# Edge loop of a graph attention kernel: an item's weighted sums ahead of the next item's scores

## The chip, the cores and the metric

The kernel runs on one core of one Trainium2 chip. The metric is the device time in microseconds (us) of one execution; lower is better. The engines of the core are TensorE (PE in the profile, its weight loads PEld), VectorE (DVE), ScalarE (ACT), GpSimd (POOL) and SyncE (SP, which here only issues DMAs).

## The reference

Two stages over 6250 nodes with 256 features: graph attention over 106250 edges (sorted by target), and a mixture of eight experts, of which each node uses two. Cut to what matters:

```
q = tanh(xn @ Wq + bq)          # 25 columns, xn = layernorm(x)
k = xn @ Wk + bk
w = sum(q[src] * k[dst]) / 5    # one score for each edge
ew = exp(w - max over the edges of the same dst)
gnn[dst] = sum(ew * xn[src]) / sum(ew)
x = x + gnn
x = x + sum over the two best experts of weight * (gelu(xn2 @ W1 + b1) @ W2 + b2)
```

## The kernel before

**Stages.** A first stage (to about 94 us) makes the rows xn, k, q of every node and stores them in DRAM. The edge loop (about 94 to 1181 us) does the attention. The expert stage (to the end) works through blocks of 256 tokens.

**The edge loop.** Its unit is the item: two groups of 512 edges, each group with targets in 64 neighbouring nodes. There are 106 items, numbered a = 0 to 105. For each item:

- GpSimd issues eight indirect DMAs (`gather`, L600), each of which brings 128 source rows into one of four slots of `arena_a`. Before item a's first gather it waits until the sums of item a-4 are made (`s_pv`).
- ScalarE copies the q columns out of the landed slot (`copy_q`, L1437). TensorE transposes them (`q_transposes`, L1678), ScalarE copies the result (`copy_qT`, L1442) and the keys of the targets (`copy_keys_of`, L1431). TensorE makes the scores (`scores`, L1687).
- VectorE adds the mask and takes each target's running maximum (`maximum`, L956, then L963), builds the mask of the next item (`edge_mask`, L935) and fetches its old maximum (`old_maximum`, L948). The running maximum is kept online: `alpha` rescales what was summed before.
- ScalarE takes the exponential (`exponentials`, L1446, L1447). TensorE transposes it (`prob_transposes`, L1694), ScalarE copies that (`copy_probs`, L1452), TensorE makes the weighted sums of the gathered rows (`sums`, L1702, 16 matmuls of 64 x 257 into one of two banks), and VectorE adds them to `acc` (`add_sums`, L974).

**What sets the order.** Every engine works through its own program in order; each of them is written by hand as a software pipeline, a turn of which is called item a. TensorE's turn is q transposes of a, probability transposes of a-1, scores of a, sums of a-1. ScalarE's is copy_q of a, exponentials of a-1, keys of a, copy_qT of a, copy_probs of a-1. VectorE's is maximum of a, mask and old maximum of a+1, add_sums of a-1. Four turns (j = 0 to 3, items 4k+2 to 4k+5) are a `quad`, the body of a loop. The turns of TensorE before:

```
q_transposes(number(a + 1))
prob_transposes((a - 1) % 2, number(a))
scores(number(a + 1))
sums((a - 1) % 2, (a - 1) % XSLOTS, number(a), number(a))
```

**Chunk work.** The nodes are cut into seven chunks. For six of them, inside the loop, one quad carries `ends` and the one after it `routes`. With `ends`, VectorE runs `finished` (L1033 to L1058: the chunk's residual and second layer norm) at j = 0, TensorE and ScalarE their parts of it after turn j = 1, and VectorE `logits_of` (L1073) in turn j = 1. With `routes`, VectorE runs `route` (L1093 to L1165: the choice of experts and the token lists) at j = 1, and TensorE its part (`positions`, L1770 and L1772, `products`, L1779) after turn j = 2. The seventh chunk follows the loop.

**After the loop**, TensorE makes the last item's probability transposes and sums, and then starts the expert blocks (L1803 their transposes, L1813 the hidden layer, L1822 the output layer).

Of the kernel before, what the change touches and what calls it, by code (L numbers as in the profile page):

```python
# [62 lines left out]
XSLOTS = 4  # L63
# [33 lines left out]
def build(nc, x, src, dst, Wq, bq, Wk, bk, gamma, beta, Wr, br, W1, b1, W2, b2, out):  # L97
    ctx = ExitStack()
    with ctx:
# [277 lines left out]
        def counter(eng, k):  # L377

            known = {}

            def number(a, times=1):
                if (a, times) not in known:
                    known[a, times] = times * (4 * k + a) if isinstance(k, int) else eng.to_reg(k * (4 * times) + a * times)
                return known[a, times]
            return number
# [305 lines left out]
        def _(v):  # L691
# [244 lines left out]
                                          -BIG, ALU.not_equal, ALU.mult)  # L936
                ins.then_inc(s_mask, 1)

            def old_maximum(b, tiles, a, number):

                if a > 0:
                    v.wait_ge(s_ms, number(a))
                    v.sem_inc(tk_v, 1)
                if a > 1:
                    v.wait_ge(s_al, number(a - 1))
                    v.sem_inc(tk_v, 1)
                for r in range(4):
                    ins = v.tensor_copy(nmo[quarters[r], b:b + 1], nm_all[quarters[r], bass.ds(tiles(r // 2, a)[r % 2], 1)])  # L948
                ins.then_inc(s_om, 1)

            def maximum(b, tiles, a, number):

                v.wait_ge(s_om, number(a + 1))
                v.wait_ge(s_sc, number(a + 1))
                v.sem_inc(tk_v, 1)
                v.tensor_tensor_reduce(out=sc[:, b, :].rearrange("p (j n) -> p j n", j=G), in0=score_banks[:, :, :],  # L956
                                       in1=mask[:, b, :].rearrange("p (j n) -> p j n", j=G), scale=-1.0 / DK,
                                       scalar=nmo[:, b:b + 1], op0=ALU.add, op1=ALU.min,
                                       accum_out=nbias[:, b:b + 1]).then_inc(s_nb, 1)
                v.wait_ge(s_nb, number(a + 1))  # L960
                v.sem_inc(tk_v, 1)
                for r in range(4):
                    ins = v.tensor_copy(nm_all[quarters[r], bass.ds(tiles(r // 2, a)[r % 2], 1)], nbias[quarters[r], b:b + 1])  # L963
                ins.then_inc(s_ms, 1)

            def add_sums(b, tiles, a, made, before):

                v.wait_ge(s_acc, before)
                v.wait_ge(s_pv, made)
                v.sem_inc(tk_v, 1)  # L970
                for r in range(4):
                    rows_of = quarters[r]
                    mine = acc[rows_of, bass.ds(tiles(r // 2, a)[r % 2], 1), 0:W1COLS].rearrange("p o d -> p (o d)")
                    ins = v.scalar_tensor_tensor(out=mine, in0=mine, scalar=alpha[rows_of, b:b + 1],  # L974
                                                 in1=sums_bank[b][rows_of, 0:W1COLS], op0=ALU.mult, op1=ALU.add)
                ins.then_inc(s_acc, 1)

            number = counter(v, 0)
            window, tiles, _ = item_reader(v, 0)
# [2 lines left out]
                return v.value_load(item_words[0:1, bass.ds(x * (ITEMS // 2) + a // 2, 1)], min_val=0, max_val=2 ** 31 - 1)  # L982

            edge_mask(0, 0, window, 0, 32)
            old_maximum(0, tiles, 0, number)
            maximum(0, tiles, 0, number)
            edge_mask(1, 1, window, 1, 32)
            old_maximum(1, tiles, 1, number)
            maximum(1, tiles, 1, number)
            edge_mask(0, 2, window, 2, 32)  # L990
            carried = {("word", x): v.alloc_register(f"next_word_{x}") for x in range(2)}
# [3 lines left out]
            def carry_first():  # L995
                for x in range(2):
                    v.reg_mov(carried["word", x], word(x, PEEL))
                    for a in (PEEL - 1, PEEL):
                        for h in range(2):
                            v.reg_mov(carried[a, x, h], tiles(x, a)[h])  # L1000

            carry_first()
            old_maximum(0, tiles, 2, number)
            add_sums(0, tiles, 0, XSLOTS + 1, 2)
            def quad(k, ends=None, routes=None):

                number = counter(v, k)
                window, tiles, carry = item_reader(v, k, carried)
                for j in range(4):
                    a = PEEL + j  # L1010
                    maximum(a % 2, tiles, a, number)
                    if ends is not None and j == 1:
                        logits_of(ends)
                    edge_mask((a + 1) % 2, (a + 1) % XSLOTS, window, a + 1, v.to_reg(k * 32 + 32 * ((a + 1) // XSLOTS + 1)))
                    old_maximum((a + 1) % 2, tiles, a + 1, number)
                    for x in range(2):
                        if j < 3:
                            window(x, a + 2)
                    if j == 3:
                        carry(a + 1)  # L1020
                    add_sums((a - 1) % 2, tiles, a - 1, number(a + XSLOTS), number(a + 1))
                    if ends is not None and j == 0:
                        v.wait_ge(s_acc, number(a + 2))
                        v.sem_inc(tk_v, 1)
                        finished(ends)
                    if routes is not None and j == 1:
                        route(routes)
# [169 lines left out]
            _, tiles, _ = item_reader(v, n_quads)  # L1197
# [127 lines left out]
        def _(a):  # L1325
# [91 lines left out]
            _, tiles, group = item_reader(a, 0)  # L1417
# [10 lines left out]
            def copy_keys_of(tiles, a_):  # L1428
                for r in range(4):
                    cols = slice(r * BLK, (r + 1) * BLK)  # L1430
                    ins = nc.scalar.copy(kts[:, cols], kT3[:, bass.ds(tiles(r // 2, a_)[r % 2], 1), cols].rearrange("p o n -> p (o n)"))  # L1431
                ins.then_inc(s_kts, 1)
# [7 lines left out]
            def copy_qT(done):  # L1440
                a.wait_ge(s_qt, done)
                nc.scalar.copy(qT[:, :, :].rearrange("p x n -> p (x n)"), pb[0][:, 0:2 * P]).then_inc(s_qTs, 1)  # L1442
# [7 lines left out]
            def copy_probs(b, done):  # L1450
                a.wait_ge(s_pt, done)
                nc.scalar.copy(probT[:, b, :], pb[2][:, :]).then_inc(s_pts, 1)  # L1452

            def item(tiles, a_, number, landed, between=None):
                copy_q(a_ % XSLOTS, landed)
                for x in range(2):
                    tiles(x, a_)
                exponentials((a_ - 1) % 2, number(a_))
                copy_keys_of(tiles, a_)
                copy_qT(number(a_ + 1))  # L1460
                copy_probs((a_ - 1) % 2, number(a_))
                if between is not None:
                    between()

            number = counter(a, 0)
# [129 lines left out]
        def _(pe):  # L1595
# [85 lines left out]
            def scores(done):  # L1681
                pe.wait_ge(s_kts, done)
                pe.wait_ge(s_qTs, done)
                for x_ in range(2):
                    for j in range(G):
                        band = slice(j * BAND, j * BAND + S)
                        last = mm(score_banks[HP * x_:HP * x_ + HP, j, :], kts[band, HP * x_:HP * x_ + HP], qT[band, x_, :],  # L1687
                                  start=True, stop=True)
                last.then_inc(s_sc, 1)

            def prob_transposes(b, done):
                pe.wait_ge(s_p, done)
                for j in range(G):
                    last = nc.tensor.transpose(pb[2][:, j * P:(j + 1) * P], sc[:, b, j * P:(j + 1) * P], ident[:, :])  # L1694
                last.then_inc(s_pt, 1)

            def sums(b, s, done, added):
                pe.wait_ge(s_pts, done)
                pe.wait_ge(s_acc, added)
                for j in range(G):  # L1700
                    for x_ in range(2):
                        last = mm(sums_bank[b][HP * x_:HP * x_ + HP, 0:W1COLS],  # L1702
                                  probT[:, b, j * P + HP * x_:j * P + HP * x_ + HP],
                                  xg[:, (s * 2 + x_) * G + j, 0:W1COLS], start=j == 0, stop=j == G - 1)
                last.then_inc(s_pv, 1)

            def item(a, number, between=None):
                q_transposes(number(a + 1))
                prob_transposes((a - 1) % 2, number(a))
                scores(number(a + 1))  # L1710
                sums((a - 1) % 2, (a - 1) % XSLOTS, number(a), number(a))
                if between is not None:
                    between()

# [6 lines left out]
            number = counter(pe, 0)  # L1721
# [173 lines left out]
```

## Time and profile before

| | |
|---|---|
| median of 3 runs | 1599.56 us (1598.74 to 1606.3) |
| the profiled execution, its own time | 1599.46 us |
| span of its profile | 1597.3 us |
| mean granted TensorE clock | 0.76 of full speed |
| busy: TensorE, weight loads, VectorE, ScalarE, GpSimd | 1126.9, 757.0, 841.1, 497.3, 1116.5 us |
| edge loop, first gather to the end of the last sums | 93.8 to 1181.4 us |

All numbers of the trace are us from the start of the span. "Idle before, releaser" in a row is how long the engine had been idle when the instruction began, and what is taken to have ended it; "issue" is an idle time that no semaphore of the profile explains.

### The profile page before, as it was taken

The numbers are of one execution on the slowest core, as the hardware profiler recorded it, in microseconds if no ns is written. First come the engines' busy times: TensorE is split into PE (matmuls) and PEld (weight loads), VectorE is DVE, ScalarE is ACT, GpSimd is POOL, SyncE is SP. The second block draws the span as 40 slices with busy tenths as digits, with TensorE's granted clock in tenths as the row PEclk, the third lists the DMA queues.
The fourth block names the chain that finished last, engine by engine and source line by source line (L and its number), as shares of the span: only waits on it lengthen the run. The fifth ranks groups of instructions, "written<-read, shape, count | busy, mean of one in ns | idle before, by whom it ended". The sixth has DMA issues, their size and how long they took to land.

```text
span 1597.3 us, 30435 instructions
## 1 busy us (share of the span) xinstructions
PE 1126.9 (71%) x6718; PEld 757.0 (47%) x6719; DVE 841.1 (53%) x3277; ACT 497.3 (31%) x1477; POOL 1116.5 (70%) x1111
## 2 busy tenths in 40 slices
PE   5825555666566665656665657566678999999997
PEld 5712222433243333324332333233256888888886
DVE  7724444567456755655665566555676333333332
ACT  3532222222223223222322222223243334343432
POOL 3247777777777777777777777777734776767765
PEclk9856666677667667666666676766779999999999
DMA  9474544556455655744574457445753554555544
GB/s 205 112 172 129 129 127 128 143 155 157 128 134 154 167 130 146 175 128 127 153 174 129 126 153 174 128 127 151 176 157 70 102 98 72 101 97 99 96 73 63
DMA packets 155652, 210.18 MB, mean 132 GB/s; under 512 B 59525, under 2 KB 122461, under 8 KB 155430
## 3 DMA queue, kind: packets, MB, share of 16 engines
q0 software_dynamic: 61360, 151.84, 40.3%
q1 hardware_dynamic: 74921, 40.52, 10.7%
q10 hardware_dynamic: 19278, 16.96, 4.3%
q14 instruction: 81, 0.66, 0.1%
q8 instruction: 12, 0.20, 0.1%
HBM read 174.36 MB, written 34.41 MB: 131 GB/s over the span
## 4 chain that ended last, share of the span: by engine, by line
POOL 37%; PE 30%; issue 18%; DMA 5%; DVE 4%; ACT 2%; ACTq 1%; SPq 1%; DVEq 1%; POOLq 1%
POOL arena_a L600 37%; PE pb L1813 10%; PE pb L1822 10%; PE pb L1702 4%; DMA arena_a<-rows_dram,idx 3%; PE pb L1803 1%; PE pb L1694 1%; ACT arena_b L1446 1%; ACTq L337 1%; DMA acc<-in_x_dram 1%; PE pb L1626 1%; PE pb L1687 1%; DVE st L720 1%; PE pb L1779 0%; DVE acc L730 0%
## 5 line engine op out<-in xcount | busy, mean ns | idle before, releaser
L600 POOL DMA_INDIRECT arena_a<-rows_dram,idx x848 | 816.1, 962 | 279.6 <-issue 251.6
L1702 PE MATMUL pb<-arena_a,arena_b 128*64 128x257 f32 x1696 | 343.6, 576 | 2.1 <-ACT arena_b L1452 0.7
L974 DVE SCALAR_TENSOR_TENSOR acc<-acc,alpha,pb 32x257 f32 x424 | 203.4, 480 | 111.0 <-issue 94.3
L1678 PE MATMUL pb<-ident,qs 128*128 128x128 f32 x212 | 61.2, 382 | 260.0 <-ACT qs L1437 257.8
L1702 PEld LDWEIGHTS pb<-arena_a,arena_b 128*64 128x64 f32 x1696 | 168.7, 208 | 150.6 <-issue 101.8
L1437 ACT COPY qs<-arena_a 128x200 f32<-128x200 f32 x106 | 38.9, 367 | 571.6 <-DMA arena_a<-rows_dram,idx 539.6
L956 DVE CUSTOM_DVE_ANT_0 arena_b<-pb,mask,nmo 128x512 f32<-128x512 f32 x106 | 79.6, 751 | 239.0 <-issue 219.5
L644 POOL DMA_INDIRECT out_dram<-arena_a,tokB x104 | 166.1, 1597 | 44.4 <-issue 27.9
L1694 PE MATMUL pb<-ident,arena_b 128*128 128x128 f32 x424 | 107.6, 402 | 124.5 <-ACT arena_b L1446 122.3
L1813 PE MATMUL pb<-arena_a,arena_b 128*128 128x256 f32 x832 | 190.5, 382 | 1.2 <-ACT arena_a L1550 1.2
L1822 PE MATMUL pb<-arena_b,arena_a 128*128 128x256 f32 x832 | 188.7, 380 | 0.6 <-DVE arena_a L1222 0.6
L1678 PEld LDWEIGHTS pb<-ident,qs 128*128 128x128 f32 x212 | 27.2, 176 | 316.3 <-ACT qs L1437 306.9
L1813 PEld LDWEIGHTS pb<-arena_a,arena_b 128*128 128x128 f32 x832 | 158.8, 192 | 23.5 <-issue 1.4
L1561 ACT ACTIVATE arena_a<-pb,b1e 128x256 f32<-128x256 f32 x208 | 98.6, 474 | 219.5 <-PE pb L1813 219.5
L1822 PEld LDWEIGHTS pb<-arena_b,arena_a 128*128 128x128 f32 x832 | 154.4, 191 | 19.7 <-DVE arena_a L1222 0.8
L1222 DVE TENSOR_TENSOR arena_a<-pb,arena_b 128x256 f32<-128x256 f32 x104 | 43.9, 424 | 204.2 <-PE pb L1822 204.0
L623 POOL DMA_INDIRECT arena_a<-xn_dram,gidx x100 | 99.6, 996 | 66.4 <-PE pb L1803 44.5
L1694 PEld LDWEIGHTS pb<-ident,arena_b 128*128 128x128 f32 x424 | 69.1, 200 | 158.9 <-ACT arena_b L1446 154.8
L1446 ACT ACTIVATE arena_b<-arena_b,nbias 128x512 f32<-128x512 f32 x106 | 76.5, 721 | 134.3 <-issue 65.9
L935 DVE TENSOR_SCALAR mask<-arena_b,win_node 64x512 bf16<-64x512 int16 x214 | 81.8, 382 | 16.4 <-issue 12.0
L1687 PE MATMUL pb<-qT,kts 25*64 25x128 f32 x1696 | 75.2, 426 | 7.6 <-ACT qT L1442 6.6
L963 DVE COPY nm_all<-nbias 32x1 f32 x424 | 61.5, 145 | 22.0 <-DVE nbias L956 6.1
(236 smaller groups left out, 1208.0 us busy)
## 6 DMA issues: line engine op xcount, KB each, us to landing
arena_a<-rows_dram,idx POOLq DMA_INDIRECT x848
arena_b<-dst_dram SPq DMA_DIRECT2D x210, 64.0 KB
arena_b<-in_L_ffn_W_dram SPq DMA_DIRECT2D x16, 512.0 KB, 4.9
rows_dram<-acc SPq DMA_DIRECT2D x12, 493.5 KB, 5.7
acc<-in_x_dram SPq DMA_DIRECT2D x13, 448.0 KB, 14.8
xn_dram<-arena_a ACTq DMA_DIRECT2D x6, 910.0 KB, 7.0
out_dram<-arena_a ACTq DMA_DIRECT2D x12, 448.0 KB
idx<-srccol SPq DMA_DIRECT2D x214, 2.0 KB
```

What stands on the lines that cost most here:

```text
L600: g.indirect_dma_start(out=xg[:, (s * 2 + x_) * G + j, :], out_offset=None, in_=rows_dram[:, :], in_offset=bass.IndirectOffsetOnAxis(ap=id ...
L623: g.indirect_dma_start(out=xrows[:, k, :], out_offset=None, in_=xn_dram[0:rows_there, :], in_offset=bass.IndirectOffsetOnAxis(ap=columns[: ...
L644: g.indirect_dma_start(out=out[:, :], in_=ybuf[:, k, :], in_offset=None, out_offset=bass.IndirectOffsetOnAxis(ap=tokB[:, k:k + 1], axis=0) ...
L974: ins = v.scalar_tensor_tensor(out=mine, in0=mine, scalar=alpha[rows_of, b:b + 1], in1=sums_bank[b][rows_of, 0:W1COLS], op0=ALU.mult, op1= ...
L1446: nc.scalar.activation(sc[:, b, :], sc[:, b, :], ACT.Exp, bias=nbias[:, b:b + 1], scale=-1.0).then_inc(s_p, 1)
L1561: nc.scalar.activation(hT[:, m, :], banks[m][:, 0:ST], ACT.Gelu, bias=b1e[:, m:m + 1]).then_inc(b_g, 1)
L1678: last = nc.tensor.transpose(pb[0][:, x_ * P:(x_ + 1) * P], qs[:, x_, :, :].rearrange("p j s -> p (j s)"), ident[:, :])
L1687: last = mm(score_banks[HP * x_:HP * x_ + HP, j, :], kts[band, HP * x_:HP * x_ + HP], qT[band, x_, :], start=True, stop=True)
L1694: last = nc.tensor.transpose(pb[2][:, j * P:(j + 1) * P], sc[:, b, j * P:(j + 1) * P], ident[:, :])
L1702: last = mm(sums_bank[b][HP * x_:HP * x_ + HP, 0:W1COLS], probT[:, b, j * P + HP * x_:j * P + HP * x_ + HP], xg[:, (s * 2 + x_) * G + j, 0 ...
L1813: last = mm(banks[m][:, 0:ST], w1s[:, b, c, m * P:(m + 1) * P], xT[:, c, :], start=c == 0, stop=c == 1, skip_group_check=True)
L1822: last = mm(pb[3 + k2][:, 0:D], hT[:, c, k2 * P:(k2 + 1) * P], w2s[:, b, c, :], start=c == 0, stop=c == 3)
```

## The change

In each turn TensorE makes the sums of a-1 before the scores of a. ScalarE copies the probabilities of a-1 before q of a. VectorE does `add_sums` of a-1 before `maximum` of a, where it stood after the old maximum of a+1. `old_maximum` gets the name `take_maximum`; this alters nothing. The first two items are written out by hand and follow the same order.

```diff
@@ VectorE, items 0 to 2
             edge_mask(0, 0, window, 0, 32)
-            old_maximum(0, tiles, 0, number)
+            take_maximum(0, tiles, 0, number)
             maximum(0, tiles, 0, number)
             edge_mask(1, 1, window, 1, 32)
-            old_maximum(1, tiles, 1, number)
+            take_maximum(1, tiles, 1, number)
+            add_sums(0, tiles, 0, XSLOTS + 1, 2)
             maximum(1, tiles, 1, number)
             edge_mask(0, 2, window, 2, 32)
...
             carry_first()
-            old_maximum(0, tiles, 2, number)
-            add_sums(0, tiles, 0, XSLOTS + 1, 2)
+            take_maximum(0, tiles, 2, number)
@@ VectorE, quad
                 for j in range(4):
                     a = PEEL + j
+                    add_sums((a - 1) % 2, tiles, a - 1, number(a + XSLOTS), number(a + 1))
                     maximum(a % 2, tiles, a, number)
                     if ends is not None and j == 1:
                         logits_of(ends)
                     edge_mask((a + 1) % 2, (a + 1) % XSLOTS, window, a + 1, v.to_reg(k * 32 + 32 * ((a + 1) // XSLOTS + 1)))
-                    old_maximum((a + 1) % 2, tiles, a + 1, number)
+                    take_maximum((a + 1) % 2, tiles, a + 1, number)
                     for x in range(2):
                         if j < 3:
                             window(x, a + 2)
                     if j == 3:
                         carry(a + 1)
-                    add_sums((a - 1) % 2, tiles, a - 1, number(a + XSLOTS), number(a + 1))
                     if ends is not None and j == 0:
@@ ScalarE, item
                 copy_keys_of(tiles, a_)
+                copy_probs((a_ - 1) % 2, number(a_))
                 copy_qT(number(a_ + 1))
-                copy_probs((a_ - 1) % 2, number(a_))
@@ TensorE, item
                 prob_transposes((a - 1) % 2, number(a))
+                sums((a - 1) % 2, (a - 1) % XSLOTS, number(a), number(a))
                 scores(number(a + 1))
-                sums((a - 1) % 2, (a - 1) % XSLOTS, number(a), number(a))
```

**TensorE, the loop over quads.** The first two turns of the body. L1678 are the q transposes, L1694 the probability transposes, L1687 the scores, L1702 the sums; before:

```order
L1678 MATMUL pb<-ident,qs 128x128 x2
L383 REGISTER_ALU
L1694 MATMUL pb<-ident,arena_b 128x128 x4
L1687 MATMUL pb<-qT,kts 64x128 x8
L1702 MATMUL pb<-arena_a,arena_b 64x257 x8
L383 REGISTER_ALU
L1678 MATMUL pb<-ident,qs 128x128 x2
```

And of the change:

```order
L1678 MATMUL pb<-ident,qs 128x128 x2
L383 REGISTER_ALU
L1694 MATMUL pb<-ident,arena_b 128x128 x4
L1702 MATMUL pb<-arena_a,arena_b 64x257 x8
L1687 MATMUL pb<-qT,kts 64x128 x8
L383 REGISTER_ALU
L1678 MATMUL pb<-ident,qs 128x128 x2
```

Only the sums and the scores have changed places.

**VectorE, the end of `route` in the quad with routes.** L1161 to L1165 are its last three instructions, L974 is `add_sums`, L956 `maximum`; before:

```order
L1161 TENSOR_SCALAR xnT<-pb,arena_b 128x408
L1162 TENSOR_TENSOR ltok<-ltok,pb 128x408
L1165 TENSOR_TENSOR ltok<-ltok,xnT 128x408
L383 REGISTER_ALU
L956 ISA arena_b,nbias<-pb,mask,nmo 128x512
```

And of the change:

```order
L1161 TENSOR_SCALAR xnT<-pb,arena_b 128x408
L1162 TENSOR_TENSOR ltok<-ltok,pb 128x408
L1165 TENSOR_TENSOR ltok<-ltok,xnT 128x408
L383 ISA
L974 ISA
L974 SCALAR_TENSOR_TENSOR acc<-acc,alpha,pb 32x257
```

Between `route` and the maximum of the next item there are now the four instructions of `add_sums`; before, they stood ahead of `route`.

## Rows read from the trace of the kernel before

**Rows 1.** Waits of GpSimd: engine, line, releaser: us in total, times, longest.

```profile
POOL arena_a L600 <- issue: 251.6, 826, 0.3
POOL arena_a L600 <- PE pb L1702: 6.4, 21, 0.3
```

**Rows 2.** Line L600, the gathers: ns min/median/max, first and last start.

```profile
L600 POOL DMA_INDIRECT arena_a<-rows_dram,idx x848: 950/957/1137, 93.8 to 1166.9; - x170
```

**Rows 3.** Timeline, items 52 to 54: start us, us, engine, line [idle before].

```profile
651.49 0.74 DVE L956 CUSTOM_DVE_ANT_0 arena_b<-pb,mask,nmo 128x512 f32<-128x512 f32 x1
...
652.28 0.72 ACT L1446 ACTIVATE arena_b<-arena_b,nbias 128x512 f32<-128x512 f32 x1 [4.14 <-DVE nbias L956]
...
653.05 1.12 PE L1694 MATMUL pb<-ident,arena_b 128*128 128x128 f32 x4 [3.18 <-ACT arena_b L1446]
...
654.10 0.73 PE L1687 MATMUL pb<-qT,kts 25*64 25x128 f32 x16
654.21 0.59 ACT L1452 COPY arena_b<-pb 128x512 f32<-128x512 f32 x1 [0.29 <-PE pb L1694]
654.85 3.69 PE L1702 MATMUL pb<-arena_a,arena_b 128*64 128x257 f32 x16
...
655.88 1.97 DVE L974 SCALAR_TENSOR_TENSOR acc<-acc,alpha,pb 32x257 f32 x4 [1.48 <-issue]
...
657.88 0.75 DVE L956 CUSTOM_DVE_ANT_0 arena_b<-pb,mask,nmo 128x512 f32<-128x512 f32 x1
...
667.24 0.75 DVE L956 CUSTOM_DVE_ANT_0 arena_b<-pb,mask,nmo 128x512 f32<-128x512 f32 x1 [4.30 <-issue]
```

**Rows 4.** Timeline: the sums of item 18, the first gather of item 22.

```profile
300.56 3.69 PE L1702 MATMUL pb<-arena_a,arena_b 128*64 128x257 f32 x16
...
316.30 0.95 POOL L600 DMA_INDIRECT arena_a<-rows_dram,idx  x1 [0.30 <-issue]
```

**Rows 5.** Line L1033, the first instruction of `finished`.

```profile
L1033 DVE RECIPROCAL rl<-acc x7: 201/201/202, 299.2 to 1185.1; 128x7 f32 x6, 128x7 f32<-128x7 f32 x1
```

**Rows 6.** Timeline, quad with ends: maximum 34, add_sums 33, `finished`, sums 35.

```profile
454.09 0.75 DVE L956 CUSTOM_DVE_ANT_0 arena_b<-pb,mask,nmo 128x512 f32<-128x512 f32 x1 [6.19 <-issue]
...
459.23 1.96 DVE L974 SCALAR_TENSOR_TENSOR acc<-acc,alpha,pb 32x257 f32 x4 [1.80 <-issue]
...
461.45 0.20 DVE L1033 RECIPROCAL rl<-acc 128x7 f32 x1 [0.27 <-DVE acc L974]
...
482.33 3.53 PE L1702 MATMUL pb<-arena_a,arena_b 128*64 128x257 f32 x16
```

**Rows 7.** Timeline, quad with routes: sums 51, and `route` after TensorE's positions.

```profile
636.41 3.29 PE L1702 MATMUL pb<-arena_a,arena_b 128*64 128x257 f32 x16
...
640.03 0.22 DVE L1127 TENSOR_TENSOR slotv<-pb,ebase 128x56 f32<-128x56 f32 x1 [2.71 <-issue]
```

**Rows 8.** Windows: us, busy PE, PEld, DVE, ACT, POOL, granted clock, DMA.

```profile
654.85:658.50 3.65, 3.65 (x16) 1.71 (x16) 2.54 (x5) 0.00 (x0) 2.73 (x4) 0.50 0.49 124
1163.92:1165.88 1.96, 1.95 (x23) 1.05 (x16) 1.88 (x5) 0.00 (x0) 1.35 (x3) 1.00 0.66 142
```

**Rows 9.** Line L1702, all sums: ns min/median/max; and its group on the page.

```profile
L1702 PE MATMUL pb<-arena_a,arena_b x1696: 377/635/691, 119.9 to 1181.0; 128*64 128x257 f32 x189
...
L1702 PE MATMUL pb<-arena_a,arena_b 128*64 128x257 f32 x1696 | 343.6, 576 | 2.1 <-ACT arena_b L1452 0.7
```

**Rows 10.** Timeline, the last items: sums 104, maximum 105, transposes 105, add_sums 104, sums 105.

```profile
1174.11 3.69 PE L1702 MATMUL pb<-arena_a,arena_b 128*64 128x257 f32 x16
...
1174.35 0.75 DVE L956 CUSTOM_DVE_ANT_0 arena_b<-pb,mask,nmo 128x512 f32<-128x512 f32 x1 [2.01 <-issue]
...
1177.73 0.99 PE L1694 MATMUL pb<-ident,arena_b 128*128 128x128 f32 x4
1178.05 1.96 DVE L974 SCALAR_TENSOR_TENSOR acc<-acc,alpha,pb 32x257 f32 x4 [0.78 <-PE pb L1702]
...
1179.40 1.96 PE L1702 MATMUL pb<-arena_a,arena_b 128*64 128x257 f32 x16 [0.68 <-ACT arena_b L1452]
```

More of the change, by code:

```diff
@@ L937, in edge_mask, with take_maximum @@
                 ins.then_inc(s_mask, 1)
-            def old_maximum(b, tiles, a, number):
+            def take_maximum(b, tiles, a, number):
                 if a > 0:
```

## The prediction

> **What bounds the kernel now.** I looked first at the waits of GpSimd, then at the line of the gathers. GpSimd hardly waits: before 826 of the 848 gathers it is idle for at most 0.3 us, and before 21 more, where TensorE's sums end that idle time, it is no longer either [rows 1]. The gathers start from 93.8 to 1166.9 us, 1073.1 / 847 = 1.267 us apart, and the median takes 0.957 [rows 2]: they are issued back to back through the whole loop. So the edge loop is bound by GpSimd at 8 x 1.267 = **10.13 us an item**, and TensorE, VectorE and ScalarE work behind it with slack. The slack has one place: item a's gathers wait for the sums of a-4. The sums of item 18 end at 300.56 + 3.69 = 304.25, and item 22's gather starts at 316.30 [rows 4]: 12.0 us. A faster order of TensorE can gain nothing there. The question is whether the new order can still keep up.
>
> **The chain from one maximum to the next.** At TensorE's lower clock, from the starts of one item [rows 3]: maximum to exponential 652.28 - 651.49 = 0.79, to the transposes 0.77, to copy_probs 1.16, to the sums 654.85 - 654.21 = 0.64, the sums 3.69. Together 7.05 us from a maximum's start to the end of its sums. Then add_sums: its start is 0.25 after the sums' end (1178.05 against 1174.11 + 3.69 [rows 10]), and the next maximum starts 657.88 - 655.88 = 2.00 later [rows 3].
>
> Before, this is no loop. The scores of a+1 stand ahead of the sums of a, and the maximum of a+1 ahead of add_sums of a: item 105's maximum starts at 1174.35, while item 104's sums have just begun (1174.11) [rows 10].
>
> With the change it is one. TensorE makes the scores of a+1 (0.73 [rows 3]) after the sums of a, beside add_sums; VectorE must finish add_sums of a before the maximum of a+1; and the exponential, transposes and sums of a+1 need that maximum. One turn cannot be shorter than 7.05 + 0.25 + 2.00 = **9.30 us**, against 10.13 of GpSimd. In a plain stretch this fits: the exponential waits for the next item's copy_q anyway, and nothing moves. But an item that has fallen behind wins back only 10.13 - 9.30 = 0.83 us a turn.
>
> **Where items fall behind.** Twice per chunk, six chunks, VectorE does a long piece of chunk work. I take the interval from the end of one item's sums to the end of the next one's.
>
> - `finished`: after the maximum of 34 come the rest of its turn and then `finished`. The old maximum is taken by 459.23 - 1.80 = 457.43, and the loads after it last 1.80 (the idle time ahead of add_sums), so `finished` would start 459.23 - 454.09 = 5.14 after the maximum. From its start to the end of the sums of 35 it is 482.33 + 3.53 - 461.45 = 24.41 [rows 6]; add_sums of 34, now between `finished` and the maximum of 35, hides behind ScalarE's and TensorE's part of `finished`. Interval: 5.14 + 24.41 - 7.05 = **22.5 us**.
> - `route`: its second part waits for TensorE's positions, 640.03 - (636.41 + 3.29) = 0.33 after the sums of 51 [rows 7]; now the scores of 52 (0.73) come between. From there to the maximum of 52 it is 651.49 - 640.03 = 11.46 [rows 3, 7], then add_sums of 51, which stood ahead of `route`, 2.00, then 7.05. Interval: 0.33 + 0.73 + 11.46 + 2.00 + 7.05 = **21.6 us**.
>
> Each is 12.4 or 11.4 us over GpSimd's 10.13, against a slack of 12.0 that only grows by 0.83 a turn. `finished` first runs at item 18 (299.2 us [rows 5]); it takes all the slack. Four ordinary turns on, `route` finds 3 us and stalls the gathers for 8; the next `finished` is six or ten turns on and finds at most 8 of the 12.4. Once behind, the loop stays behind: it goes at the chain's pace from item 18 to 105.
>
> **The sum.** From the sums of 18 to those of 105 there are 87 intervals: 6 x 22.5 + 6 x 21.6 + 75 x 9.30 = 135.0 + 129.6 + 697.5 = 962.1 us. Item 18's sums are not moved (304.25), so the last sums end at 1266.4 instead of 1179.40 + 1.96 = 1181.36 [rows 10]: **+85.0**. The expert stage behind them is not touched and is bound by TensorE; I cost it at nothing, as all of it starts from TensorE's last sums.
>
> **TensorE's clock.** This is the term with two ends. The sums take 3.69 at a granted clock of 0.50 (the 1.2 GHz level) and 1.96 at 1.00 (2.4 GHz) [rows 8]. A matmul of them has a median of 635 ns, a least of 377 and a mean of 576 [rows 9], so about (635 - 576) / (635 - 377) = 23% of this work ran at the upper level. If that stayed, a turn would lose 0.23 x 1.73 = 0.4, and 75 turns 30 us; if none did, nothing. Now TensorE's work ahead of the sums is shorter: transposes, then 0.64 us of nothing, where the scores joined them without a gap. I take a third of the share, 8%: 75 x 0.08 x 1.73 = 10.4 us. So +85.0 - 10.4 = **+74.6**, and 1599.46 (the profiled execution's own time, 0.1 under the median of the runs) gives **1674 us**.
> The Trainium skill, "TensorE: Matmul & The Clock Gate", Part 1, says that the throttled clock is the default and that activity releases it; by that alone, with idle time ahead of each burst and another after it, I would put the share near nothing, and the sum would be 1684.
>
> **What else moves.** ScalarE's copy_probs goes ahead of copy_qT: 0.59 us of copy later for q, hidden behind the sums of 3.69, which now precede the scores. Without that cover it would cost 0.6 a turn. No DMA is moved. On SP, the load of targets of a+2 waits for the mask of a, which comes 2 to 5 us later and is needed two turns (20 us) on. At a quad's start VectorE has a loop overhead, 4.30 us of idle time ahead of the maximum of item 54, whose scores were long there [rows 3]. It stood between add_sums and maximum and now precedes add_sums, beside the 7.05 + 0.25 = 7.3 us in which the sums come; from the maximum, 457.43 - 454.09 = 3.34 of work [rows 6] and 4.30 just fill them. Bounds: 0 to 1 us in each of some 25 quads; I take 0.
>
> **Rivals.**
> - *The clock rises in the backlog.* If half of the sums ran at the upper level, the turn would be 9.30 - 0.87 = 8.4, and 1.7 us would come back per turn: 7 over the four turns between the two pieces, all or nearly all over six or ten. Each chunk then stalls 11.4 - 7 = 4.4, six of them 26, and the last backlog with the tail adds some 10: about 1636. For it: items that worked off a backlog before had some fast sums, and 23% overall [rows 9]. Against: there the scores joined the sums.
> - *GpSimd stays the bound* (not slower). The place is the slack of 12.0 us [rows 4] against the excess of the chunk pieces. If these cost VectorE's order 4 us less than I work out (under 8 of excess each), they fit within the slack and what the turns give back (3.3 and 5 to 8.3), and no gather waits. What is left is the tail: the maximum of 105 waits for add_sums of 104, until 1178.05 + 2.00 = 1180.05, its transposes start 1.56 later, at 1181.61 instead of 1177.73 [rows 10]: +3.9, 1603.4. For it: 827 of 848 gathers show no tie to the sums. Against: both intervals are added up from rows of this trace, and even now they nearly fill the slack.
> The Trainium skill, "Perfetto Trace Analysis", section "Identifying the Most-Contended Engine", has one improve the engine with the highest occupancy; by that rule GpSimd is the edge loop's, its work is unchanged, and this rival's time would follow.
> - *Faster.* Slots come free before the gathers ask for them already; all that is above their median and its 0.3 us of idle time is 848 x (1.267 - 0.957 - 0.30) = 8 us, 1591 [rows 1, 2]. Nothing in the rows promises it.
>
> **How the numbers follow.** The forecast, chain-bound from item 18 on: 0.75, 1674. The clock rises: 0.12, 1636. GpSimd stays the bound: 0.09, 1603. Faster: 0.02. Beyond 1695, with the loop overhead in the chain: 0.02. The low end takes in the clock rival, 1632; the high end is 1599.5 + 85 and 10 for intervals that are a little longer, 1695. The measurement tells from no change what is over 0.5%, 8 us: faster 0.02, same 0.09, slower 0.89.
>
> **What would show it.** Right: the gathers' last start near 1250 instead of 1166.9; GpSimd idle for tens of us in total, released by L1702, in pieces of some 2 to 8 us, two for each chunk, four items behind its two pieces of chunk work; in a backlog L956 starting right behind L974, and sums 9.3 us apart; idle time of L1694 ended by the exponential; L956 of item 52 behind L974. The expert stage as long as before (416 us from the last sums). Wrong: gathers still 1.267 us apart to the end (then the intervals were too long), or sums of 1.96 us in the backlog (then the clock).

## The result, and the profile after

The changed kernel takes 1683.31 us (median of 10 runs, 1680.19 to 1690.37) against 1601.36 for the kernel before (10 runs): ratio 1.0515, 95% interval 1.0493 to 1.0537, about +82 us. The profiled executions have spans of 1679.8 and 1597.3 us, 82.5 apart.

First the engines, from the page of the changed kernel: busy us (share of the span) x instructions.

```profile
PE 1169.7 (70%) x6718; PEld 778.3 (46%) x6719; DVE 840.1 (50%) x3277; ACT 495.2 (29%) x1477; POOL 1113.5 (66%) x1111
```

Every engine has as many instructions as before. TensorE is busy 43 us longer with the same ones, at a mean granted clock of 0.719 against 0.759; the others are no busier than before, GpSimd even 3 us less. So, but for that clock, the time is in waiting. The waits of the changed kernel: engine, line, releaser: us in total, times, longest.

```profile
ACT arena_b L1446 <- DVE nbias L956: 481.7, 90, 10.7
DVE acc L974 <- PE pb L1702: 375.3, 84, 8.4
PE pb L1694 <- ACT arena_b L1446: 270.9, 106, 5.2
POOL arena_a L600 <- issue: 246.6, 805, 1.5
ACT qs L1437 <- DMA arena_a<-rows_dram,idx: 153.3, 34, 11.2
POOL arena_a L600 <- PE pb L1702: 82.0, 42, 8.7
```

Two of these in the kernel before:

```profile
ACT arena_b L1446 <- DVE nbias L956: 63.3, 21, 4.8
ACT qs L1437 <- DMA arena_a<-rows_dram,idx: 539.6, 91, 12.6
```

The last row of the changed kernel answers to [rows 1]: GpSimd now waits for TensorE's sums, 82.0 us in all, where that was 6.4 in pieces of 0.3. The first three rows are the three links of the chain: the exponential waits for the maximum (90 of 106 times, 21 before), add_sums for the sums, the transposes for the exponential. ScalarE used to wait for the gathers' landing, 91 times; it still does 34 times. The gathers' line, answering to [rows 2]:

```profile
L600 POOL DMA_INDIRECT arena_a<-rows_dram,idx x848: 947/953/1210, 95.4 to 1236.9; - x170
```

Each is as short as before, but they spread over 1141.5 us instead of 1073.1. Behind the last of them the last sums end 25.2 us later, where it was 13.5: the slack is used up too. One of the longest waits, in the timeline of GpSimd (item 28's first gather, which needs the sums of item 24):

```profile
379.24 0.95 POOL L600 DMA_INDIRECT arena_a<-rows_dram,idx  x1 [0.30 <-issue]
387.75 0.96 POOL L600 DMA_INDIRECT arena_a<-rows_dram,idx  x1 [7.55 <-PE pb L1702]
```

**A turn in the backlog**, items 31 and 32, the timeline after, answering to [rows 3]:

```profile
442.71 1.97 DVE L974 SCALAR_TENSOR_TENSOR acc<-acc,alpha,pb 32x257 f32 x4 [3.66 <-PE pb L1702]
...
444.71 0.75 DVE L956 CUSTOM_DVE_ANT_0 arena_b<-pb,mask,nmo 128x512 f32<-128x512 f32 x1
...
445.50 0.72 ACT L1446 ACTIVATE arena_b<-arena_b,nbias 128x512 f32<-128x512 f32 x1 [5.36 <-DVE nbias L956]
...
446.27 1.11 PE L1694 MATMUL pb<-ident,arena_b 128*128 128x128 f32 x4 [3.05 <-ACT arena_b L1446]
...
447.43 0.58 ACT L1452 COPY arena_b<-pb 128x512 f32<-128x512 f32 x1 [0.55 <-PE pb L1694]
...
448.06 3.69 PE L1702 MATMUL pb<-arena_a,arena_b 128*64 128x257 f32 x16 [0.68 <-ACT arena_b L1452]
...
451.69 0.72 PE L1687 MATMUL pb<-qT,kts 25*64 25x128 f32 x16
452.00 1.46 DVE L974 SCALAR_TENSOR_TENSOR acc<-acc,alpha,pb 32x257 f32 x3 [4.23 <-issue]
```

Each instruction but the scores starts when the one above it has ended, or at most 0.3 us later: add_sums to add_sums is 452.00 - 442.71 = 9.29 us, against the 9.30 of the forecast. The scores (L1687) run beside add_sums and are in nobody's way.

**The chunk piece `finished`**, answering to [rows 6]: the maximum of 34, the start of `finished`, add_sums of 34, the maximum and the sums of 35.

```profile
471.88 0.75 DVE L956 CUSTOM_DVE_ANT_0 arena_b<-pb,mask,nmo 128x512 f32<-128x512 f32 x1
...
477.02 0.20 DVE L1033 RECIPROCAL rl<-acc 128x7 f32 x1 [1.78 <-issue]
...
488.08 1.96 DVE L974 SCALAR_TENSOR_TENSOR acc<-acc,alpha,pb 32x257 f32 x4
...
490.07 0.75 DVE L956 CUSTOM_DVE_ANT_0 arena_b<-pb,mask,nmo 128x512 f32<-128x512 f32 x1
...
498.42 3.69 PE L1702 MATMUL pb<-arena_a,arena_b 128*64 128x257 f32 x16 [0.68 <-ACT arena_b L1452]
```

`finished` starts 5.14 us behind the maximum, to the hundredth what was worked out. From it to the end of the sums of 35 it is 25.09, where 24.41 was taken.

From the ends of all sums in the records of L1702, the intervals that the prediction summed (means; ends of the last sums in us of each span):

```
                     finished x6   route x6   ordinary x75   sums 18 end   last sums end
forecast                22.5         21.6        9.30          304.25        1266.4 (1256.0 with the clock term)
after                   23.3         21.2        9.20          305.9         1263.0
```

The loop's first gather came at 95.4 instead of 93.8. Measured from it, the last sums end 1167.6 us later, against 1087.6 before: +80.0.

**The clock.** The sums' line and the granted clock of the loop (busy PE, PEld, DVE, ACT, POOL, then the clock), answering to [rows 8, 9]; the last row is that of the kernel before:

```profile
L1702 PE MATMUL pb<-arena_a,arena_b x1696: 381/635/691, 120.6 to 1262.4; 128*64 128x257 f32 x189
```

```profile
L1702 PE MATMUL pb<-arena_a,arena_b 128*64 128x257 f32 x1696 | 383.7, 632 | 71.6 <-ACT arena_b L1452 71.6
```

```profile
95.00:1237.00 1142.00, 689.60 (x4329) 364.37 (x4329) 606.68 (x2275) 287.68 (x1008) 812.93 (x848) 0.62 0.53 136
```

```profile
94.00:1167.00 1073.00, 656.03 (x4361) 349.06 (x4359) 612.45 (x2293) 291.60 (x1016) 815.01 (x848) 0.66 0.57 144
```

The mean is 632 ns against a median of 635: by the prediction's own measure a share of 1% at the 2.4 GHz level, where it was 23% before. The granted clock of the whole loop fell less, from 0.66 to 0.62: part of TensorE's other work still ran at the upper level.

### The profile page after: what moved, and what is told of

It reads as the page before. It is cut to its first block, busy times and chain, and to the rows that moved or that the text cites. A ratio compares the mean times of both kernels' runs of the same rounds, so it can differ in the third digit from the quotient of the medians.

```text
span 1679.8 us, 30363 instructions
## 1 busy us (share of the span) xinstructions
PE 1169.7 (70%) x6718; PEld 778.3 (46%) x6719; DVE 840.1 (50%) x3277; ACT 495.2 (29%) x1477; POOL 1113.5 (66%) x1111
## 4 chain that ended last, share of the span: by engine, by line
PE 52%; DVE 18%; issue 8%; ACT 8%; POOL 5%; DVEq 3%; DMA 3%; ACTq 2%; SPq 0%; POOLq 0%
PE pb L1702 19%; PE pb L1822 9%; PE pb L1813 9%; DVE acc L974 7%; PE pb L1694 5%; POOL arena_a L600 4%; DVE arena_b L956 4%; ACT arena_b L1446 4%; ACT arena_b L1452 3%; PE pb L1687 2%; PE pb L1748 1%; PE pb L1803 1%; PE pb L1754 1%; ACTq L337 1%; PE pb L1626 1%
## 5 line engine op out<-in xcount | busy, mean ns | idle before, releaser
L600 POOL DMA_INDIRECT arena_a<-rows_dram,idx x848 | 813.7, 960 | 351.9 <-issue 246.6
L1702 PE MATMUL pb<-arena_a,arena_b 128*64 128x257 f32 x1696 | 383.7, 632 | 71.6 <-ACT arena_b L1452 71.6
L974 DVE SCALAR_TENSOR_TENSOR acc<-acc,alpha,pb 32x257 f32 x424 | 203.3, 479 | 430.3 <-PE pb L1702 375.3
L1694 PE MATMUL pb<-ident,arena_b 128*128 128x128 f32 x424 | 110.4, 411 | 270.9 <-ACT arena_b L1446 270.9
L1702 PEld LDWEIGHTS pb<-arena_a,arena_b 128*64 128x64 f32 x1696 | 181.6, 224 | 234.1 <-issue 121.9
L1694 PEld LDWEIGHTS pb<-ident,arena_b 128*128 128x128 f32 x424 | 69.8, 201 | 304.1 <-ACT arena_b L1446 304.1
L1678 PE MATMUL pb<-ident,qs 128*128 128x128 f32 x212 | 58.7, 369 | 79.4 <-ACT qs L1437 67.5
L935 DVE TENSOR_SCALAR mask<-arena_b,win_node 64x512 bf16<-64x512 int16 x214 | 81.4, 380 | 16.5 <-issue 12.1
L956 DVE CUSTOM_DVE_ANT_0 arena_b<-pb,mask,nmo 128x512 f32<-128x512 f32 x106 | 79.6, 751 | 14.6 <-PE pb L1687 11.3
L1452 ACT COPY arena_b<-pb 128x512 f32<-128x512 f32 x106 | 62.0, 585 | 51.5 <-PE pb L1694 49.2
L1678 PEld LDWEIGHTS pb<-ident,qs 128*128 128x128 f32 x212 | 26.6, 172 | 107.6 <-ACT qs L1437 75.7
```

The costliest lines, as they stand in the source:

```text
L600: g.indirect_dma_start(out=xg[:, (s * 2 + x_) * G + j, :], out_offset=None, in_=rows_dram[:, :], in_offset=bass.IndirectOffsetOnAxis(ap=id ...
L1702: last = mm(sums_bank[b][HP * x_:HP * x_ + HP, 0:W1COLS], probT[:, b, j * P + HP * x_:j * P + HP * x_ + HP], xg[:, (s * 2 + x_) * G + j, 0 ...
```

## The experiments

The theory: add_sums, between the sums and the next maximum on VectorE, closes a chain from turn to turn (9.2 to 9.3 us, against 10.13 of GpSimd), and twice per chunk the chunk work puts the loop so far behind that the chain never catches up. The rivals: TensorE's new order and its lower clock; ScalarE's order; late gathers themselves. All ratios are to the kernel before, timed on the same chip.

### Which engine's order costs

**e1_vector_old**: TensorE and ScalarE in the new order, VectorE in the old one. Its edit is the change without the VectorE part, so its VectorE program is that of the kernel before.

```diff
@@ against the changed kernel, VectorE, quad
-                    add_sums((a - 1) % 2, tiles, a - 1, number(a + XSLOTS), number(a + 1))
                     maximum(a % 2, tiles, a, number)
...
+                    add_sums((a - 1) % 2, tiles, a - 1, number(a + XSLOTS), number(a + 1))
                     if ends is not None and j == 0:
```

> TensorE and ScalarE in the new order, VectorE in the old one. Theory (the turn is slow because add_sums stands between the sums and the next maximum on VectorE): the maximum of a+1 now only waits for the scores behind the sums, 0.73 + 0.25 instead of 0.25 + 2.00, so a turn in a backlog is 7.05 + 0.98 = 8.0 us, 2.1 us come back per turn, and only a little of the chunk work stalls the gathers: 1605 to 1630 us, ordinary turns of 8.0 in a backlog. Rival (TensorE's new order and its lower clock ahead of the sums cost the time): it stays near the changed kernel, 1670 to 1690.

**e2_vector_only**: the change in VectorE alone.

```diff
@@ against the changed kernel
                 copy_keys_of(tiles, a_)
-                copy_probs((a_ - 1) % 2, number(a_))
                 copy_qT(number(a_ + 1))
+                copy_probs((a_ - 1) % 2, number(a_))
...
-                sums((a - 1) % 2, (a - 1) % XSLOTS, number(a), number(a))
                 scores(number(a + 1))
+                sums((a - 1) % 2, (a - 1) % XSLOTS, number(a), number(a))
```

> VectorE in the new order, TensorE and ScalarE in the old one. Theory (the serial chain over add_sums): the chain does not contain the scores, so a turn is still about 9.3 us at the lower clock and most of the slowdown stays: 1655 to 1685. Where it is shorter than the changed kernel, it is by the sums that run at the upper clock because the scores join them again. Rival (TensorE's order and clock): back to 1600 to 1620.

**e3_scalar_only** has only ScalarE's two lines swapped: the probabilities are copied ahead of the transposed q (`copy_qT`), and still behind `copy_q`. **e4_tensor_only** only TensorE's.

```diff
@@ e3, against the kernel before
-                copy_qT(number(a_ + 1))
                 copy_probs((a_ - 1) % 2, number(a_))
+                copy_qT(number(a_ + 1))
@@ e4, against the kernel before
-                scores(number(a + 1))
                 sums((a - 1) % 2, (a - 1) % XSLOTS, number(a), number(a))
+                scores(number(a + 1))
```

> ScalarE alone in the new order: the scores of a wait for copy_probs of a-1 and then copy_qT, about 1 us more ahead of the sums in each turn. Theory: hidden in the slack of 12 us, as no chain from turn to turn arises: 1598 to 1610. Rival (ScalarE's order is a part of the slowdown): over 1620.

> TensorE alone in the new order. Theory: the same as with ScalarE in the new order too, since copy_qT comes long before the scores either way: 1605 to 1630, within 5 us of e1. Rival (TensorE's order costs by itself): 1670 to 1690.

Measured:

```
                  median us   ratio (95% interval)        ordinary turns
e2_vector_only     1673.34    1.0468 (1.0437 to 1.0500)   9.14
e1_vector_old      1625.74    1.0177 (1.0144 to 1.0210)   8.46
e4_tensor_only     1625.61    1.0168 (1.0140 to 1.0195)   8.45
e3_scalar_only     1607.17    1.0048 (1.0022 to 1.0075)   8.49
```

All four lie in their expected ranges. VectorE's order alone brings +75 of the +82 us. The timeline of e2, two turns in a backlog:

```profile
708.74 0.75 DVE L956 CUSTOM_DVE_ANT_0 arena_b<-pb,mask,nmo 128x512 f32<-128x512 f32 x1
711.35 0.73 PE L1687 MATMUL pb<-qT,kts 25*64 25x128 f32 x16
712.10 3.69 PE L1702 MATMUL pb<-arena_a,arena_b 128*64 128x257 f32 x16
715.86 0.95 POOL L600 DMA_INDIRECT arena_a<-rows_dram,idx  x1 [0.30 <-PE pb L1702]
716.04 1.96 DVE L974 SCALAR_TENSOR_TENSOR acc<-acc,alpha,pb 32x257 f32 x4 [3.94 <-PE pb L1702]
718.03 0.75 DVE L956 CUSTOM_DVE_ANT_0 arena_b<-pb,mask,nmo 128x512 f32<-128x512 f32 x1
```

The scores stand ahead of the sums again and join them, and the maxima are still 9.29 us apart: the chain does not contain the scores. Nor is it the clock. e1 has the changed kernel's granted clock in its loop, 0.62, and takes 58 us less; e2 has 0.65 there, near the 0.66 of the kernel before, and takes nearly as long as the changed kernel.

TensorE's order costs less by itself, but not nothing: it too makes a chain, through the scores (maximum, exponential, transposes, sums, scores, maximum), of 8.0 us. The four turns behind each `finished` took 7.6 us each on average in e4, some of them at the upper clock, and the gathers stalled for 18 us. e1 and e4 agree within 1 us: ScalarE's order adds nothing once TensorE's is new. Alone it costs half a per cent. In e3 each of the 106 scores waits 1.0 us for the later copy_qT, and nine gathers stall, 6 us in all; that the one causes the other is my reading. The parts do not add up: 75 + 27 + 9 is more than 82. The longer chain, over add_sums, seems to cover the one over the scores. What TensorE's and ScalarE's order add to e2 is 10 us, and the intervals show where: `finished` pieces of 23.3 instead of 22.8 us, route pieces of 21.2 instead of 20.6, turns of 9.20 instead of 9.14.

The profiled executions do not start the loop at the same time, though the first stage is the same code: the first gather comes between 93.8 and 100.2 us in those with eight gathers an item. So differences of some us are better read from there. Measured from the first gather, the last sums end 68.6 us later than before in e2, 80.0 in the changed kernel, 23.9 in e1, 20.9 in e4 and 5.7 in e3.

### Is the chain serial, and do the gathers matter?

**e5_pad_before** and **e6_pad_after**: one more instruction in each add_sums, on data that nothing else uses. It took 1.22 us.

```diff
@@ both
                 v.wait_ge(s_pv, made)
                 v.sem_inc(tk_v, 1)
+                v.tensor_reduce(spare[:, :], ones[:, :].unsqueeze(1).to_broadcast([P, 8, P]), axis=XY_AXIS, op=ALU.add)
                 for r in range(4):
```

> The kernel before with one idle-cost instruction more in each add_sums (a reduction over 1024 elements, about 1.1 us). Theory: add_sums lies off the path between two maxima there, so it costs at most some us where the gathers have the least slack: 1600 to 1608.

> The changed kernel with the same instruction in each add_sums. Theory (every turn from item 18 on is one serial chain through add_sums): ordinary turns of 9.2 + 1.1 = 10.3 us, also in the first 18 items; 75 turns and the 6 route pieces, 81 x 1.1 = 89 us more than the changed kernel, in all 1765 to 1780. Rival (VectorE's adds are hidden behind the gathers or TensorE): less than 20 us more, under 1705.

The kernel before takes 1603.68 us with it (1.0016, 0.9999 to 1.0033): no difference that can be told. The changed kernel takes 1780.3, +97 to itself and just above the expected 1765 to 1780; ordinary turns take 10.39 us instead of 9.20. VectorE's timeline in e6, where L972 is the added instruction and L976 `add_sums`:

```profile
544.44 1.22 DVE L972 TENSOR_REDUCE spare<-ones 128x1 f32<-128x1024 f32 x1 [4.17 <-PE pb L1704]
545.58 1.95 DVE L976 SCALAR_TENSOR_TENSOR acc<-acc,alpha,pb 32x257 f32 x4
...
555.90 1.95 DVE L976 SCALAR_TENSOR_TENSOR acc<-acc,alpha,pb 32x257 f32 x4
```

From add_sums to add_sums it is 10.32 us, where it was 9.29: 1.03 more. add_sums starts 1.14 after the added instruction, which itself starts 0.1 sooner after the sums than add_sums did. The rest of the 1.19 in the mean comes from the turns after a route quad (12.1 to 12.2 us instead of 10.2 to 10.7) and from less work at the upper clock. 106 instructions of 1.2 us cost too little to be told in one order and 97 us in the other.

**e7_half_before** and **e8_half_after**: four gathers an item instead of eight, so that half of each slot keeps rows from one load ahead of the loop. GpSimd then needs 5 us an item. For half of the edges the sums are made over other rows than the reference asks for; the order of the work stays.

```diff
@@ both
-                    for j in range(G):
+                    for j in range(G // 2):
                         g.indirect_dma_start(
...
+            g.dma_start(xg[:, :, :], rows_dram[0:XSLOTS * 2 * G * P, :].rearrange("(n p) r -> p n r", p=P)).then_inc(s_fill, 16)
+            g.wait_ge(s_fill, 16)
```

> The kernel before with four gathers an item instead of eight (the other half of the slots keep rows from one load ahead of the loop, so the scores and sums are over other rows for half of the edges). GpSimd then needs 5.1 us an item and bounds nothing. Theory: the old order is not a chain, ordinary turns fall to 7 to 8 us, the time to about 1440 to 1490, with some 20 us in it for the load ahead of the loop.

> The changed kernel with four gathers an item, in the same way. Theory (bound by the chain, not by late gathers): ordinary turns stay at 9.2 us from the first item on, and the time at 1670 to 1700, the load ahead of the loop included. Rival (the gathers and the slots that come free late are what makes it slow): it falls like the kernel before, to 1440 to 1500.

e7 takes 1407.25 us and e8 1688.42. With half of its gathers gone the kernel before gains 193 us; the changed one gains nothing, and its ordinary turns are 9.20 us as with all of them. Its first 17 turns, which GpSimd used to set at 10.15, fall to 9.15; the 27 us won by item 18 go to the load ahead of the loop, which puts the first gather at 116.7 us, and to the expert stage, which takes 10 us longer with these rows. GpSimd's waits in e8:

```profile
POOL arena_a L600 <- PE pb L1708: 597.3, 102, 19.1
POOL arena_a L600 <- issue: 103.0, 321, 2.0
```

It now waits for the sums at nearly every item (L1708 is that kernel's line of them): late gathers are an effect, not the cause.

e7 fell below its expected 1440: its turns took 6.05 us and not 7 to 8. I had not allowed for the clock: its sums have a median of 432 ns a matmul.

```profile
L1708 PE MATMUL pb<-arena_a,arena_b x1696: 377/432/691, 136.2 to 978.3; 128*64 128x257 f32 x189
```

### Does the loop ever catch up?

**e9_route_before** and **e10_route_after**: three of the same reductions in each of the six route pieces.

```diff
@@ both, route
                 if placed is not None:
                     placed()
+                for i in range(3 if not last else 0):
+                    v.tensor_reduce(spare[:, i:i + 1], ones[:, :].unsqueeze(1).to_broadcast([P, 8, P]), axis=XY_AXIS, op=ALU.add)
                 for u in range(CH):
```

> The kernel before with three reductions of 1.2 us (the same instruction as in e5) more in each of the six route pieces, 3.6 us a chunk. Theory: they go into the slack that the route leaves there, 2.4 to 3.3 us, so that at most 1 us a chunk is seen: 1600 to 1608 us.

> The changed kernel with the same reductions. Theory (the loop is behind from the first chunk on and never catches up, so whatever a piece of chunk work takes comes out in full): 6 x 3.6 = 22 us more than the changed kernel, 1700 to 1709. Rival (the backlog is worked off between the pieces, and only the turns count): within 8 us of the changed kernel, under 1692.

e10 takes 1700.9 us, 17.6 more than the changed kernel, at the lower edge of what was expected: route pieces 24.6 us instead of 21.2, 6 x 3.4 = 20 us, of which ordinary turns gave back some (9.17 instead of 9.20). The rival's bound, under 1692, is exceeded. e9 takes 1609.42 (1.0037, 1.0023 to 1.0052), 6.4 more than the kernel before, where at most 1 us a chunk was expected: the slack there was used up and a little more, and six gathers stalled for 6.4 us in all, where none did before.

## Why the prediction was right

- **The bound before**: GpSimd, as said. With half of the gathers gone the kernel before is 193 us faster (e7), and none of the new orders brought a gain.
- **The chain of 9.30 us**: measured 9.29 at 1.2 GHz [rows 3 against the turn above], and shown to be serial by e6 (1.03 us more between two add_sums lengthen the turn by 1.03) and independent of the scores by e2.
- **Plain stretches unchanged**: the first 17 turns took 10.15 us, GpSimd's pace, and item 18's sums ended 210.4 us after the first gather, against 210.5 before.
- **The chunk pieces**: 23.3 and 21.2 us against 22.5 and 21.6. `finished` was sized 0.8 short: of the 25.09 us in its example 0.6 more went into TensorE's part of it, and 0.16 into the sums, almost all of it at 1.2 GHz now (the granted clock over TensorE's part was 0.53, and 0.59 before). Together 6 x 0.8 - 6 x 0.4 = +2.4 us.
- **The clock term was near in size and wrong in its source.** I put it into the sums alone: 8% of them at 2.4 GHz, a credit of 10.4 us. They gave less. By the prediction's measure the share was 1%; by the lengths of their blocks, on average 3.62 us in an ordinary turn instead of 3.69, it was 4%, or 5.6 us in 75 turns. The probability transposes, which the term left out, gave more: from their start to copy_probs an ordinary turn took 1.05 us on average instead of 1.16, or 7.9 us in all. Together 13.5 us, 3 more than the credit. That the total came near is luck. The transposes of item 33, after 2.53 us of idle time, and the window over them with its granted clock of 1.00:

```profile
464.78 0.66 PE L1694 MATMUL pb<-ident,arena_b 128*128 128x128 f32 x4 [2.53 <-ACT arena_b L1446]
```

```profile
464.78:465.44 0.66, 0.66 (x4) 0.42 (x4) 0.65 (x2) 0.60 (x5) 0.66 (x1) 1.00 0.88 167
```

The rule of the Trainium skill ("TensorE: Matmul & The Clock Gate", Part 1: the throttled clock is the default), as the prediction used it, would have put the share near nothing. For the sums the trace comes near that, with 1 to 4%; for the transposes it does not: 0.10 us of the 0.45 between their two lengths, 1.11 and 0.66, was won on average, over a fifth. The measured 1683 lies at the 1684 of that sentence by chance: its sum leaves out these 13.5 us and about as many that were lost elsewhere.

- **VectorE's loop overhead, taken at 0**, showed in five of the 75 turns, those right after a route quad, which took 10.2 to 10.7 us. One of them in VectorE's timeline after:

```profile
564.35 0.62 DVE L948 COPY nmo<-nm_all 32x1 f32 x4
570.43 1.96 DVE L974 SCALAR_TENSOR_TENSOR acc<-acc,alpha,pb 32x257 f32 x4 [5.46 <-issue]
```

Here add_sums starts after 5.46 us of idle time, 1.8 us after its sums ended (568.7) instead of 0.25. These five quads lost 1.0 to 1.5 us each, more than the bound of 0 to 1, and the others nothing: some 6 us in all, where 0 were taken and at most 25 allowed.

- **The sum**: +80.0 to the last sums instead of +74.6, from +2.4 in the chunk pieces, +6 of loop overhead and -3 of the clock; with 1.6 us more ahead of the loop and 0.9 more behind it, 82.5.
- **Signs**: GpSimd stalled 13 times, for 1.6 to 8.7 us, and 12 of these stand where they were forecast, four items behind the twelve chunk pieces (items 23, 28, 39, 44 and so on). The gathers' last start was named as near 1250 and was 1236.9. That was wrongly worked out: item 105's gathers start at the sums of 101, four turns ahead of the end, 1266.4 - 10.4 - 4 x 9.3 = 1219, and last 9 us, which makes 1228.
- **The rivals**: the clock did not rise in the backlog (no sums of 1.96 us at all), and GpSimd did not stay the bound. The page "Perfetto Trace Analysis" (the Trainium skill) has one improve the engine with the highest occupancy first. In the edge loop that is GpSimd, busy for 815.0 of 1073 us before and 812.9 of 1142 after: its busy time stayed while the kernel became 5% slower. So the trace does not bear out a time read off it, as this rival read it.

## What to carry to other kernels

In a software pipeline, write down for each engine what stands between item a's operation and item a+1's, and look for a loop through several engines; its length is the least time of a turn, however low each engine's occupancy is. Such a loop may be shorter than the present bound and still cost: it sets how fast the pipeline recovers, so compare what it gives back per turn (here 0.83 us) with what the irregular pieces take (here 12 us, twice a chunk) and with the slack of the buffers (12 us). An operation that only drains a result, as add_sums does, belongs behind the operation that the next item waits for.

## What the runs showed of the hardware

The granted clock of the edge loop lay between TensorE's two levels and moved with the order of its work. In the kernel before, e2 and e3, where the scores join the sums without a gap, it was 0.66, 0.65 and 0.64; in the changed kernel, e1 and e4, where TensorE idles 0.7 us ahead of the sums, it was 0.62 in each. TensorE was busy for 60 to 63% of the loop in all six, so its busy share does not tell them apart. With the same idle time but longer turns, in e6, it was 0.64. In e7, where the gathers bound nothing, it was busy for 67% and the clock was 0.73; the loop's sums had a median of 432 ns a matmul there, against 635 in the kernel before and in the changed one. Why the clock goes with the order stays open.

In the ordinary turns of the changed kernel behind item 18, no block of sums ran at 2.4 GHz throughout, but the probability transposes did in nine of 75, after 2.5 us of idle time.
